# Splitting twelve of 32 float32 products into rounded passes, and meeting the output weights before the attention's mixing

**Profiler page.** How to read it: one execution, slowest core, us unless ns; L and a number is a source line. 1 busy time by engine, 2 the same in 40 slices (tenths; PEclk the granted TensorE clock), 3 DMA queues, 4 the chain that set the end, 5 groups by cost and what they waited for, 6 DMA issues and landing times. The chain is left out here.

```text
span 5171.5 us, 59210 instructions
## 1 busy us (share of the span) xinstructions
PE 4273.3 (83%) x18682; PEld 2329.8 (45%) x18682; DVE 3488.1 (67%) x9953; ACT 2344.6 (45%) x4468; POOL 121.2 (2%) x264
## 2 busy tenths in 40 slices
PE   2666767675767685749999999999999999999998
PEld 1444444444444443424444444444444444444444
DVE  4655556564647464647777777777777777777776
ACT  2313131413131313226666656666566666566665
POOL 0000000000000000000000000000000000000000
PEclk9676768685858585869999999999999999999999
DMA  3000000000000000000000000000000000000000
GB/s 100 1 6 1 6 1 6 1 6 0 6 0 6 1 6 1 6 22 21 4 4 20 3 21 4 4 21 4 5 20 4 4 20 3 21 4 4 20 4 10
DMA packets 23235, 52.12 MB, mean 10 GB/s; under 512 B 10864, under 2 KB 19184, under 8 KB 20464
## 3 DMA queue, kind: packets, MB, share of 16 engines
q1 hardware_dynamic: 22496, 45.34, 2.9%
q10 hardware_dynamic: 400, 2.62, 0.2%
HBM read 46.91 MB, written 1.05 MB: 9 GB/s over the span
## 5 line engine op out<-in xcount | busy, mean ns | idle before, releaser
L1346 PE MATMUL ps<-wts,table 128*128 128x512 f32 x4096 | 2119.9, 600 | 23.7 <-DVE wts L1472 21.3
L1472 DVE SCALAR_TENSOR_TENSOR wts<-ps,exps 128x512 f32<-128x512 f32 x2048 | 1399.5, 690 | 646.4 <-ACT exps L1425 439.3
L1425 ACT ACTIVATE exps<-ps,shift 128x512 f32<-128x512 f32 x2048 | 1373.6, 685 | 959.5 <-PE ps L1334 958.4
L1346 PEld LDWEIGHTS ps<-wts,table 128*128 128x128 f32 x4096 | 755.5, 191 | 658.7 <-DVE wts L1472 300.6
L1334 PE MATMUL ps<-mixes,sel 128*128 128x512 f16 x2048 | 780.8, 382 | 15.8 <-issue 13.6
L874 PE MATMUL ps<-path,tree_w 128*128 128x512 f16 x2040 | 481.8, 390 | 17.6 <-DVE path L1031 16.8
L1334 PEld LDWEIGHTS ps<-mixes,sel 128*128 128x128 f16 x2048 | 200.3, 98 | 407.9 <-issue 298.5
L261 ACT ACTIVATE std<-var 128x4 f32<-128x4 f32 x80 | 16.4, 205 | 709.1 <-DVE var L251 709.1
L1034 DVE TENSOR_TENSOR path<-path,turn 128x2048 f16<-128x2048 f16 (+2 forms) x264 | 301.5, 1180 | 46.4 <-DVE path L1034 25.8
L874 PEld LDWEIGHTS ps<-path,tree_w 128*128 128x128 f16 x2040 | 200.8, 101 | 242.4 <-DVE path L1031 19.8
L274 PE MATMUL ps<-packed,n 128*64 128x128 f32 x640 | 78.5, 425 | 163.7 <-DVE n L255 104.5
(11 more groups left out here) (257 smaller groups left out, 5264.6 us busy)
## 6 DMA issues: line engine op xcount, KB each, us to landing
table<-table_dram SPq DMA_DIRECT2D x9, 2048.0 KB, 7.7
front<-head_dram SPq DMA_DIRECT2D x65, 128.0 KB, 2.1
path<-win_dram SPq DMA_DIRECT2D x9, 640.0 KB, 3.9
path<-tree_w_dram SPq DMA_DIRECT2D x11, 512.0 KB, 14.8
path<-tree_w_dram ACTq DMA_DIRECT2D x5, 512.0 KB, 20.9
path<-wide_dram SPq DMA_DIRECT2D x1, 1920.0 KB, 11.2
packed<-pack_dram SPq DMA_DIRECT2D x1, 1902.0 KB, 20.8
wo<-head_dram SPq DMA_DIRECT2D x64, 16.0 KB, 2.0
```

What stands on the lines that cost most here:

```text
L1346: pe.matmul(m.ps[:, 4 + u % 2, :], m.table[:, table, c * 128:(c + 1) * 128], m.wts[:, (u * CHUNKS + c) % 4, :], start=c == 0, stop=c == CH ...
L1425: a.activation(m.exps[:, n % 4, :], m.ps[:, c % 4, :], ACT.Exp, bias=m.shift[:, 0:1]).then_inc(s["exp"], 1)
L1472: v.scalar_tensor_tensor(m.wts[:, n % 4, :], m.ps[:, c % 4, :], 0.0, m.exps[:, n % 4, :], ALU.is_ge, ALU.mult).then_inc(s["weights"], 1)
```

**Timings so far.**

| what | value |
|---|---|
| time, median of 3 runs | 5174.52 us (5170.11 to 5182.03) |
| the profiled execution's own time | 5173.25 us |
| its span | 5171.5 us |
| granted TensorE clock, mean of the span | 0.87 |
| TensorE busy (matmul) | 4273.3 us, 83% |
| weight loads busy | 2329.8 us, 45% |
| VectorE busy | 3488.1 us, 67% |
| ScalarE busy | 2344.6 us, 45% |
| GpSimd busy | 121.2 us, 2% |

**Computes.**

```python
q = (x @ Wq).reshape(b, n, HEADS, DIM) * DIM ** (-0.5)
kv_scores, indices = _pk(x, Wq_pk, pk_keys)     # softmax of the best 16 of 4096 pairs of keys, and their places
k = jnp.einsum('bnhk,bnhkd->bnhd', kv_scores, keys_table[ind])
v = jnp.einsum('bnhk,bnhkd->bnhd', kv_scores, values_table[ind])
sim = jnp.einsum('bihd,bjhd->bhij', q, k)
sim = jnp.where(causal, sim, neg)
attn = jax.nn.softmax(sim, axis=-1)
out = jnp.einsum('bhij,bjhd->bhid', attn, v)
out = out.transpose(0, 2, 1, 3).reshape(b, n, HEADS * DIM)
return out @ Wo
```

**Change tried.** Of every 8 chunks three (1, 4 and 6; twelve of a unit's 32) get their product in another form. GpSimd copies the chunk's weights to a float32r tile (`high`) and subtracts it from the weights into a second one (`low`); once for each head it does the same with the table's twelve chunks. TensorE then runs three float32r products in place of the float32 one: low table by high weights, high table by high weights, high table by low weights. The product runs five chunks behind the sum, and `wts` has 8 buffers where it had 4. The attention's values are multiplied by the output weights straight from `kvT`, where they were turned before, so the step that mixes the values now gives the output: one product of 4 matmuls and one copy on ScalarE are gone, and the steps of attention and of the best 16 stand at other chunks.

```diff
-LAG = 3
+LAG = 5
+RING = 8
+EVERY = 8
+OF_EVERY = (1, 4, 6)
+PARTED = tuple(c for c in range(CHUNKS) if c % EVERY in OF_EVERY)
+PARTS_RING = 3
...
         if u % GROUPS == 0 and c == 0:
             pe.wait_ge(m.table_loaded[table], 16)
             pe.sem_clear(m.table_loaded[table])
-        pe.wait_ge(s["weights"], u * CHUNKS + c + 1)
+            pe.wait_ge(m.table_parted[table], 1)
+            pe.sem_clear(m.table_parted[table])
+        n = u * CHUNKS + c
         if u and c == 0:
             pe.wait_ge(s["kv"], u)
-        pe.matmul(m.ps[:, 4 + u % 2, :], m.table[:, table, c * 128:(c + 1) * 128], m.wts[:, (u * CHUNKS + c) % 4, :],
-                  start=c == 0, stop=c == CHUNKS - 1).then_inc(s["product"], 1)
-
-    def pe_attention_scores(self, pe, k, q):
+        out = m.ps[:, 4 + u % 2, :]
+        if c in PARTED:
+            at = PARTED.index(c)
+            i = u * len(PARTED) + at
+            pe.wait_ge(s["weights_parted"], i + 1)
+            high, low = (m.table_parts[:, table, part, at, :] for part in range(2))
+            pe.matmul(out, low, m.parts[:, i % PARTS_RING, 0, :], start=c == 0, stop=False)
+            pe.matmul(out, high, m.parts[:, i % PARTS_RING, 0, :], start=False, stop=False)
+            pe.matmul(out, high, m.parts[:, i % PARTS_RING, 1, :], start=False, stop=c == CHUNKS - 1).then_inc(s["product"], 1)
+        else:
+            pe.wait_ge(s["weights"], n + 1)
+            pe.matmul(out, m.table[:, table, c * 128:(c + 1) * 128], m.wts[:, n % RING, :],
+                      start=c == 0, stop=c == CHUNKS - 1).then_inc(s["product"], 1)
+
+    def pe_attention_scores(self, pe, k, q, other):
         m, s = self.m, self.s
         pe.wait_ge(s["kv"], k)
         if m.fronts:
             pe.wait_ge(s["scores"], k)
             if k > 1:
                 pe.wait_ge(s["factor_copied"], k - 1)
+                pe.wait_ge(s["output_weights"], 16 * (k - 1))
         for b in range(GS):
             at = slice(b * T, (b + 1) * T)
-            pe.transpose(m.ps[:, 6, at], m.kvT[:, at], m.w["ident"])
-        for b in range(GS):
-            at = slice(b * T, (b + 1) * T)
+            pe.matmul(m.ps[:, 6, b * F:(b + 1) * F], m.kvT[0:F, at], m.wo[:, other, :], start=True, stop=True)
             last = pe.matmul(m.ps[:, 7, at], m.queries[F:128, q, at], m.kvT[F:128, at], start=True, stop=True)
         last.then_inc(s["kv_turned"], 1)
...
-    def pe_mix(self, pe, k):
+    def pe_out(self, pe, k):
         m, s = self.m, self.s
         pe.wait_ge(s["probs_copied"], k)
-        for b in range(GS):
-            at = slice(b * T, (b + 1) * T)
-            last = pe.matmul(m.ps[0:F, 7, at], m.vals[:, b, :], m.probsT[:, at], start=True, stop=True)
-        last.then_inc(s["mixed"], 1)
-
-    def pe_out(self, pe, k, q):
-        m, s = self.m, self.s
-        pe.wait_ge(s["mixed_copied"], k)
-        if k > 1:
-            pe.wait_ge(s["output_weights"], 16 * (k - 1))
-        for b in range(GS):
-            last = pe.matmul(m.ps[:, 7, b * F:(b + 1) * F], m.mixT[:, b * T:(b + 1) * T], m.wo[:, q, :],
+        pe.wait_ge(s["values"], k)
+        for b in range(GS):
+            last = pe.matmul(m.ps[:, 7, b * F:(b + 1) * F], m.probsT[:, b * T:(b + 1) * T], m.vals[:, b, :],
                              start=True, stop=True)
         last.then_inc(s["out"], 1)
...
-    def act_mixed(self, a, k):
-        m, s = self.m, self.s
-        a.wait_ge(s["mixed"], k)
-        a.copy(m.mixT[:], m.ps[0:F, 7, :]).then_inc(s["mixed_copied"], 1)
...
+    def pool_table(self, pool, table, times):
+
+        m, s = self.m, self.s
+        pool.wait_ge(m.table_loaded[table], 16)
+        raw = m.table[:, table, :].rearrange("p (g c f) -> p g c f", c=EVERY, f=2 * F)
+        high, low = (m.table_parts[:, table, part].rearrange("p (g c) f -> p g c f", c=len(OF_EVERY)) for part in range(2))
+        for i, c in enumerate(OF_EVERY):
+            last = pool.tensor_copy(high[:, :, i, :], raw[:, :, c, :])
+        last.then_inc(s["table_high"], 1)
+        pool.wait_ge(s["table_high"], times)
+        for i, c in enumerate(OF_EVERY):
+            last = pool.tensor_tensor(low[:, :, i, :], raw[:, :, c, :], high[:, :, i, :], ALU.subtract)
+        last.then_inc(m.table_parted[table], 1)
+
+    def pool_parts(self, pool, u, c):
+        m, s = self.m, self.s
+        n, i = u * CHUNKS + c, u * len(PARTED) + PARTED.index(c)
+        high, low = (m.parts[:, i % PARTS_RING, part, :] for part in range(2))
+        pool.wait_ge(s["weights"], n + 1)
+        if i >= PARTS_RING:
+            old_u, old = divmod(i - PARTS_RING, len(PARTED))
+            pool.wait_ge(s["product"], old_u * CHUNKS + PARTED[old] + 1)
+        pool.tensor_copy(high, m.wts[:, n % RING, :]).then_inc(s["weights_high_part"], 1)
+        pool.wait_ge(s["weights_high_part"], i + 1)
+        pool.tensor_tensor(low, m.wts[:, n % RING, :], high, ALU.subtract).then_inc(s["weights_parted"], 1)
...
-        if n >= 4:
-            v.wait_ge(s["product"], n - 3)
-        v.scalar_tensor_tensor(m.wts[:, n % 4, :], m.ps[:, c % 4, :], 0.0, m.exps[:, n % 4, :], ALU.is_ge,
+        if n >= RING:
+            v.wait_ge(s["product"], n - RING + 1)
+        v.scalar_tensor_tensor(m.wts[:, n % RING, :], m.ps[:, c % 4, :], 0.0, m.exps[:, n % 4, :], ALU.is_ge,
...
-        v.tensor_copy(m.vals[:], m.ps[:, 6, :].rearrange("p (b c) -> p b c", b=GS)[:, :, 0:F]).then_inc(s["values"], 1)
+        v.tensor_copy(m.vals[:].rearrange("p b f -> p (b f)"), m.ps[:, 6, 0:GS * F]).then_inc(s["values"], 1)
...
-                    if c == 6:
-                        lay.pe_attention_scores(pe, k, (u + PLACES - 1) % PLACES)
-                    if c == 12:
+                    if c == 8:
+                        lay.pe_attention_scores(pe, k, (u + PLACES - 1) % PLACES, other)
+                    if c == 14:
                         lay.pe_turn_probs(pe, k)
-                    if c == 15:
-                        lay.pe_mix(pe, k)
-                    if c == 18:
-                        lay.pe_out(pe, k, other)
+                    if c == 17:
+                        lay.pe_out(pe, k)
...
-                    if c == 9:
+                    if c == 11:
                         lay.act_attention(a, k)
-                    if c == 13:
+                    if c == 15:
                         lay.act_probs(a, k)
-                    if c == 16:
-                        lay.act_mixed(a, k)
...
-                lay.pool_front(pool, u + 1, (j * UNITS + u + 1) % groups)
+                if u == 0:
+                    lay.pool_front(pool, 1, (j * UNITS + 1) % groups)
+                for c in PARTED:
+                    lay.pool_parts(pool, u, c)
+                    if c == PARTED[3] and u + 1 < UNITS:
+                        lay.pool_front(pool, u + 2, (j * UNITS + u + 2) % groups)
+                if u % GROUPS == GROUPS - 2:
+                    lay.pool_table(pool, (u // GROUPS + 1) % TABLES, u // GROUPS + 1)
...
-                    if c == 3:
+                    if c == LAG:
                         lay.dve_kv(v, k, other)
-                    if c == 7:
+                    if c == 9:
                         lay.dve_values(v, k)
-                    if c == 8:
+                    if c == 10:
                         lay.dve_attention_max(v, k)
-                    if c in (6, 9):
-                        lay.dve_first8(v, k, int(c == 9))
-                    if c in (10, 11):
-                        lay.dve_strike8(v, c - 10)
+                    if c in (6, 7):
+                        lay.dve_first8(v, k, c - 6)
+                    if c in (8, 11):
+                        lay.dve_strike8(v, int(c == 11))
...
-                m.wts = sb(phase, "wts", [128, 4, TOK])
+                m.wts = sb(phase, "wts", [128, RING, TOK])
+                m.parts = sb(phase, "parts", [128, PARTS_RING, 2, TOK], F32R)
+                m.table_parts = sb(phase, "table_parts", [128, TABLES, 2, len(PARTED), 2 * F], F32R)
                 m.kvT = sb(phase, "kvT", [128, TOK])
                 m.vals = sb(phase, "vals", [128, GS, F])
                 m.msk = sb(phase, "msk", [128, TOK])
                 m.probs3 = sb(phase, "probs3", [128, TOK])
                 m.probsT = sb(phase, "probsT", [128, TOK])
-                m.mixT = sb(phase, "mixT", [F, TOK])
```

More of the change, by code:

```diff
@@ L28 @@
 F16 = mybir.dt.float16
+F32R = mybir.dt.float32r
 SEQS, T_IN, F = 32, 256, 64
@@ L1270 @@
              "sum", "exp", "weights", "product", "kv", "kv_turned", "values", "masked", "attn_max", "attn_exp",
-             "probs_turned", "probs_copied", "mixed", "mixed_copied", "out", "out_added", "dve", "output_weights")
+             "probs_turned", "probs_copied", "out", "out_added", "dve", "output_weights",
+             "weights_high_part", "weights_parted", "table_high")
     def __init__(self, m, groups, heads):
@@ L1611, in _ @@
             lay.pool_front(pool, 1, 0)
+            lay.pool_table(pool, 0, 1)
         @block.tensor
```

(8 more changed lines are left out.)

**After the run.** New time over old: 1.0527, so slower.

The changed kernel takes 5445.27 us (median of 4 runs, 5441.05 to 5450.57) against 5173.2 us for the kernel before in the same comparison: a ratio of 1.0527, with a 95% interval of 1.0514 to 1.0539. It is 272 us slower. The forecast was 160 us faster.

A forecast was written before the change was run, and what follows sets the result against it. TensorE was taken to set the pace, VectorE next. Savings of 3.2 us a unit (205 us), less 30 us for a nearly full VectorE and 10 to 30 for splitting the table, left about 160: 5015 us, between 4940 and 5120.

The forecast's parts named there:

- it fits: GpSimd's cast and subtraction per parted chunk: 24 to 35 us a unit, within 41 us and behind five chunks of lag.
- VectorE's limit: Chunks 6 to 23, where the best 16 are sought: VectorE nearly full, so 0.5 us a unit, 30 us, taken off.
- 3.2 us a unit off TensorE's work: TensorE's saving from float32r passes (2.6) and the dropped mixing product (1.1), less 0.5 given back: 205 us in all.
- a product less: Mixing product and its loads go, about 1.1 us a unit; turning the values as a product gives back 0.5.
- The float32r term: Twelve chunks a unit: three passes at the f16 price take 0.65 us, saving 0.21 each, 2.6 a unit, 165 us.
- the table's splitting: GpSimd's splitting before each of 8 heads: some 6 us each, perhaps costing another 10 to 30 us in all.
- The rival named in the prediction: Float32r passes take 0.43 us each, three take 1.29, kernel ends at about 5460 us; chance of slower overall 0.08.
- its second way to lose: GpSimd too slow for three chunks in eight eats the gain, at about 5200 us; chance of slower overall 0.08.

**Why the prediction was wrong.**

**Main cause: GpSimd's splitting holds up VectorE.** The change gives GpSimd twelve casts (631 ns) and twelve subtractions (1282 ns) in each of 64 units. While one runs, several of VectorE's operations that read and write SBUF do not finish until it ends: the floor, 4 numbers per partition, took 930 ns in place of 158, the splitting of the scores 1094 in place of 422, one sum of candidates 992 in place of 202; VectorE was busy 257 us longer for the same 9953 instructions. With GpSimd's operations cut to one column and all else kept the kernel took 5140 us in place of 5445, and the lengths were back. With the same GpSimd work added to the kernel before, on tiles of its own that nobody waits for, 5171 us became 5509 and the same operations grew to the same lengths. So neither the float32r passes nor a wait for data is needed for it. The Trainium skill (SBUF — State Buffer, section "SBUF: two separate sides") describes a pair of ports that VectorE and GpSimd share under an exclusive lock, taken by GpSimd's operations and by VectorE's two-port or two-SBUF-input ones, the loser blocked until the other ends. The trace agrees: the floor ended at 3500.53, with GpSimd's subtraction (3500.50), and the weights, one of whose inputs is in PSUM, kept 0.69 us wholly beside another subtraction.

**The step that failed.** The prediction asked of GpSimd only whether it finishes in time: two operations a chunk, 24 to 35 us a unit, "it fits". It does take 23 us for these (12 x 1.91; the lower end of its own figures gives 23 too, not 24), yet the question was what its 23 us do to an engine that the same text called nearly full between chunks 6 and 23. For VectorE's limit it had taken off 30 us, and for GpSimd's effect on VectorE nothing; GpSimd's work on the weights cost 305. TensorE's own wait for GpSimd's parts, 1.7 us a unit in the changed kernel, is in these 305, but hardly sets the time: 46 of its 52 us between 3000 and 4516 us fall where VectorE has no idle time above 0.06 us, and so does not depend on it, and TensorE then waits 3.1 us for VectorE all the same. With the added work in the kernel before there is no such wait at all, and that work cost 338 us.

**How it reaches the end.** VectorE's best 16, floor and split are a chain, and TensorE turns the split scores at a fixed place. Ahead of the end of the split VectorE works without idle time for 15.5 us a unit when GpSimd's operations are cut to one column, and for 19.3 in the changed kernel: what prolongs an operation there prolongs the unit, and these 3.8 us are most of the 4.8 (305 us over 64 units). TensorE's wait for the split grew from 0.6 to 3.1 us a unit, but only about 0.8 of that is GpSimd's doing (96.9 us over 31 units against 80.1 over 34): it was 2.2 with the new order alone and 2.4 with the passes and GpSimd cut short. After it a float32 product took 1.92 us in place of 1.02, and the granted clock over 4.2 us was 0.60. TensorE's busy time for the same 19190 instructions was 96 us longer than with GpSimd cut short (4218 against 4123), at a clock of 0.95 against 0.96 over 1000 us; what the fall alone costs here was not run by itself.

**A second error, in the gain.** Forecast were 3.2 us a unit off TensorE's work, with 0.5 lost. The new order alone, with all products in float32, took 5187 us against 5171: nothing gained from a product less. With a lag of five chunks in place of three, two products that TensorE used to run before it needs the split scores come after them; its wait there was 2.2 us where it had been 0.6, a growth of 1.6 us, about what two products of 0.86 take. Between 3000 and 4516 us the clock was at its lower level (1.2 GHz in place of 2.4) for 20 us in the kernel before and for 123 with the new order; in 27 of its 34 units it fell while TensorE waited for the split or within 1.4 us after. With those steps two chunks later it was 14 us, and the same kernel took 5068 us. So one fixed place cost 119 us, 88 of them in TensorE's busy time. That the lag brought this about is argued from the program and from the 1.6 us; the lag was not put back alone. The later kernel is 107 us faster than the kernel before (5068 against 5175 in the same comparison), but that is not the new order's gain alone: the kernel before had 0.6 us of the same wait, and was not run with its steps moved.

**The float32r term.** The price of a pass was a guess, and close: three take 0.70 us against 0.86 for the float32 product, a saving of 0.16 and not 0.21 a chunk, 123 us at the most. Measured with GpSimd cut short, the table's splitting included, it was 46 us, and 39 with the later places. With the later places the waits on VectorE stand at the sums (1.9 us a unit against 1.5 without the passes), as one expects where VectorE is the next limit: for 15.5 us of a unit (median) it has no idle time in either run, and passes that fall there can save nothing. That this is all of the missing part was not shown.

**The rival named in the prediction** had the time nearly right (5460 us) for a cause that did not occur: float32r passes of 0.43 us. In steady chunks they follow at 0.23. Nor was GpSimd too slow, its second way to lose: it was busy for 517 of 1000 us.

**The steps in a row.** New order +16 us, float32r passes -46, GpSimd's casts +61, its subtractions +244: +275. These are differences between neighbouring runs from the kernel before to the changed one, so their sum must meet the measured +272 and proves nothing; what each is worth in another order was not measured. The casts' and subtractions' shares hang on a single run. The table's splitting took GpSimd 5.6 us each time (6 forecast); what it costs the kernel was not measured alone.

**What to carry to other kernels.**

Before idle GpSimd is given SBUF work, look at what VectorE does meanwhile: if a chain of its SBUF operations without idle time is what others wait for, those of the kinds named below may last until GpSimd's operation ends, and that goes into the time one for one. Count what a GpSimd operation would meet, not only how long it takes; whether several short ones in place of a long one would help was not run. A longer lag between two stages moves work behind every fixed place in the program; look whether each place where an engine meets another's late result has to move with it. A term of a sum (a cheaper pass) is worth only what the next engine leaves free.

**What the runs showed of the hardware that was not expected.**

- The hold does not scale with VectorE's operation but with what is left of GpSimd's: the floor of 4 numbers per partition, begun with 0.9 us of a subtraction to go, took 0.93 us in all 31 units of the window. Nor is its cost in proportion to GpSimd's time: 61 us for 768 casts of 631 ns, 244 us for 768 subtractions of 1282 ns.
- Not every operation of VectorE on SBUF is held. Between 3000 and 4516 us of the changed kernel MAX8 stayed at 0.20 to 0.22 us though 442 of 620 began with more than 0.1 us of a GpSimd operation on the weights to go; so did the reciprocal of 4 numbers (167 ns, all 31 begun inside a subtraction) and the row maximum (675 ns, all 31). Held were operations with two inputs in SBUF (the sums of candidates, the split, the addition to `h_all`, 794 in place of 425 ns) and the TENSOR_SCALAR of 4 numbers. MATCH_REPLACE8 never began beside one, so the rows say nothing of it.
- Waits of 2.2 to 3.1 us of TensorE, once in a unit, went with a clock of 0.95 to 0.96 over 1000 us; waits that added up to 1.5 us a unit, none above 1.1 us but for one of 5.1, with 1.00. With GpSimd's work added to the kernel before, a wait of 2.0 us and 2.0 us of shorter ones a unit went with 0.97.
- A float32r pass over 512 columns takes 0.23 us beside its weight load of 0.19 us, against 0.43 us for half a float32 product.
